# Layer 2's symmetric matrix: added by an accumulating DMA instead of VectorE

## What was changed

In layer 2 `stage_a` is no longer loaded. SyncE loads the transposed rows into `stage_t` as before; GpSimd waits for that load and issues a second transfer from the matrix itself into the same slot, which adds to what stands there. VectorE keeps only the addition of the 128 x 128 identity block, and waits for the accumulating transfer (`a_added`) before it. GpSimd's addition for slot 1 is gone as well.

```diff
-                if c == 3 and after_sums:
+                load_t()
+                if LAYER[c] == 1:
                     load_a()
-                    load_t()
-                else:
-                    load_t()
-                    if LAYER[c] < 3:
-                        load_a()
...
+            def add_transposed(c, n, j):
+                tiles_from, tiles = CHUNKS[c]
+                cols = slice(tiles_from * P, (tiles_from + tiles) * P)
+                pool.wait_ge(t_loaded[j], 16 * (QT * c + n + 1))
+                pool.dma_start(stage_t[:, j, :], adj_rows[4 * n + j][:, cols],
+                               accum_op=ALU.add).then_inc(a_added[j], 16)
...
             root_degrees(2)
-            symmetrise_early()
+            for j in range(4):
+                add_transposed(3, 0, j)
+            norm_x1(11, 1)
+            add_transposed(3, 1, 0)
+            norm_x1(12, 0)
             root_degrees(3)
-            for t in range(11, T):
-                norm_x1(t, t % 2)
+            add_transposed(3, 1, 1)
...
+            with pool.Fori(2, QT) as n:
+                for j in range(4):
+                    add_transposed(3, n, j)
+            with pool.Fori(0, QT) as n:
+                for j in range(4):
+                    add_transposed(4, n, j)
...
-            def symmetrise(c, n, j):
-                k = 4 * n + j
-                done = T * (c - 3) + k + 1
-                dve.wait_ge(t_loaded[j], 16 * (QT * c + n + 1))
-                dve.wait_ge(a_loaded[j], 16 * (QT * c + n + 1))
-                nc.vector.tensor_tensor(stage_t[:, j, :], stage_t[:, j, :], stage_a[:, j, :],
-                                        ALU.add).then_inc(sym_added, 1)
-                dve.wait_ge(sym_added, done)
+            def add_identity(c, n, j):
+                dve.wait_ge(a_added[j], 16 * (QT * (c - 3) + n + 1))
                 block_at = bass.ds((4 * (n % 2) + j) * P, P)
                 which = n // 2 if c == 3 else 1 - n // 2
                 nc.vector.tensor_tensor(stage_t[:, j, block_at], stage_t[:, j, block_at], two_i[:, which, :],
                                         ALU.add).then_inc(sym_ready, 1)
...
             split_lo(2, 3, 2)
-            symmetrise(3, 0, 0)
+            add_identity(3, 0, 0)
             split_lo(2, 3, 3)
```

More of the change, by code:

```diff
@@ L125, in quantised_gnn_block @@
         a_loaded = [sem(f"a_loaded{i}") for i in range(RING)]
+        a_added = [sem(f"a_added{i}") for i in range(RING)]
         wgt_loaded = [sem(f"wgt_loaded{i}") for i in range(KC)]
@@ L148, in quantised_gnn_block @@
         rows_summed = sem("rows_summed")
-        sym_added, sym_ready = sem("sym_added"), sem("sym_ready")
-        sym_early = sem("sym_early")
+        sym_ready = sem("sym_ready")
         tile_done, tile_read = sem("tile_done"), sem("tile_read")
@@ L197, in load_step @@
                 reused = c > 0 or not isinstance(n, int) or n > 0
-                after_sums = LAYER[c] == 1 or (c == 3 and isinstance(n, int))
                 def load_t():
@@ L206, in load_a @@
                 def load_a():
-                    if reused and after_sums:
+                    if reused:
                         sp.wait_ge(rows_summed, g - RING + 1)
@@ L241, in _ @@
             for c in range(1, len(CHUNKS)):
-                for j in range(4 if c == 3 else 0):
-                    load_step(c, 0, j)
-                with sp.Fori(1 if c == 3 else 0, QT) as n:
+                with sp.Fori(0, QT) as n:
                     for j in range(4):
@@ L335, in _ @@
             root_degrees(2)
-            symmetrise_early()
-            root_degrees(3)
-            for t in range(11, T):
-                norm_x1(t, t % 2)
+            for j in range(4):
[3 more added lines that the diff above has]
+            norm_x1(12, 0)
+            root_degrees(3)
+            add_transposed(3, 1, 1)
+            norm_x1(13, 1)
+            add_transposed(3, 1, 2)
+            norm_x1(14, 0)
+            add_transposed(3, 1, 3)
+            norm_x1(15, 1)
+            with pool.Fori(2, QT) as n:
[4 more added lines that the diff above has]
+                    add_transposed(4, n, j)
         @block.scalar
@@ L844, in _ @@
             add_x(13)
-            pass_symmetrised()
+            add_identity(3, 0, 1)
             add_x(14)
@@ L849, in _ @@
             split_z(1, 0)
-            symmetrise(3, 0, 2)
+            add_identity(3, 0, 2)
             stats_x1(11, 1)
@@ L853, in _ @@
             split_z(1, 1)
-            symmetrise(3, 0, 3)
+            add_identity(3, 0, 3)
             stats_x1(12, 0)
@@ L858, in _ @@
             split_z(1, 2)
-            symmetrise(3, 1, 0)
+            add_identity(3, 1, 0)
             stats_x1(13, 1)
@@ L863, in _ @@
             split_z(1, 3)
-            symmetrise(3, 1, 1)
+            add_identity(3, 1, 1)
             stats_x1(14, 0)
@@ L867, in _ @@
             split_z(2, 0)
-            symmetrise(3, 1, 2)
+            add_identity(3, 1, 2)
             stats_x1(15, 1)
@@ L871, in _ @@
             split_z(2, 1)
-            symmetrise(3, 1, 3)
+            add_identity(3, 1, 3)
             scale_z(11, T, 4)
@@ L876, in _ @@
                 if k < T - 1:
-                    symmetrise(3, *ahead(0, k, 1))
+                    add_identity(3, *ahead(0, k, 1))
                 if k + 3 < T:
@@ L880, in _ @@
                 if k >= T - 2:
-                    symmetrise(4, 0, k - T + 2)
+                    add_identity(4, 0, k - T + 2)
             for j in range(4):
@@ L888, in _ @@
                 else:
-                    symmetrise(4, *ahead(0, j, 1))
-            symmetrise(4, 1, 1)
+                    add_identity(4, *ahead(0, j, 1))
+            add_identity(4, 1, 1)
             with dve.Fori(1, QT - 1) as n:
@@ L893, in _ @@
                     split_lo(4, n, j)
-                    symmetrise(4, *ahead(n, j, 2))
+                    add_identity(4, *ahead(n, j, 2))
             for j in range(4):
@@ L897, in _ @@
                 if j < 2:
-                    symmetrise(4, QT - 1, j + 2)
+                    add_identity(4, QT - 1, j + 2)
             for c, finish in ((5, lo_u), (6, add_x1)):
```

## What the kernel has to compute

```python
h = relu(layernorm(x))
q = quantise(relu(quantise(h) @ quantise(weight)))       # small integers, times scalars
x = x + (adj @ q) * scalars                              # kernel: layer 1
h = relu(layernorm(x))
A = (adj + adj.T) * 0.5 + I
d = rowsum(A) ** -0.5
x = x + (adj @ (d[:, None] * A * d[None, :])) @ h
```

## Baseline

| what | us |
|---|---|
| median of three runs | 515.06 |
| span of the profiled execution | 515.8 |
| TensorE busy | 501.3 (97%) |
| VectorE busy | 273.3 (53%) |
| ScalarE busy | 202.5 (39%) |
| GpSimd busy | 62.9 (12%) |
| 31 VectorE adds of the two rings | 37.8 |

### Its profile

How to read it: one execution, slowest core, us unless ns; L and a number is a source line. 1 busy time by engine, 2 the same in 40 slices (tenths; PEclk the granted TensorE clock), 3 DMA queues, 4 the chain that set the end, 5 groups by cost and what they waited for, 6 DMA issues and landing times.

```text
span 515.8 us, 6990 instructions
## 1 busy us (share of the span) xinstructions
PE 501.3 (97%) x2209; PEld 397.2 (77%) x2215; DVE 273.3 (53%) x432; ACT 202.5 (39%) x344; POOL 62.9 (12%) x133
## 2 busy tenths in 40 slices
PE   6899999999998999999999999999999999999997
PEld 2467767888766888888888888888888888888885
DVE  6888886457647976566764454261212243212125
ACT  3677777776666354431611211342112112121120
POOL 3654520122402240000000000000000000000000
PEclk9999999999998999999999999999999999999999
DMA  8967578999888664655556654223232232232604
GB/s 272 358 191 278 191 209 253 322 336 236 225 209 296 227 228 167 213 190 178 192 201 194 213 166 159 83 91 113 81 107 97 81 119 85 90 113 81 211 34 163
DMA packets 32994, 93.55 MB, mean 181 GB/s; under 512 B 3792, under 2 KB 5840, under 8 KB 32976
## 3 DMA queue, kind: packets, MB, share of 16 engines
q1 hardware_dynamic: 32400, 92.29, 55.1%
q10 hardware_dynamic: 576, 1.05, 0.5%
HBM read 89.13 MB, written 4.19 MB: 181 GB/s over the span
## 4 chain that ended last, share of the span: by engine, by line
PE 67%; DMA 3%; DVE 2%; ACT 1%; issue 1%; SPq 0%; ACTq 0%
PE bank L963 67%; DMA stage_a<-in_adj 3%; DVE x_sb L651 1%; DVE w_lo L580 1%; ACT w_hi L389 0%; DVE w_lo L576 0%; SPq L204 0%; ACT y L404 0%; ACT w_hi L385 0%; ACT stage_a L396 0%; DVE bn L618 0%; SPq L209 0%; DVE mv L623 0%; ACT moving L410 0%; ACTq L380 0%
## 5 line engine op out<-in xcount | busy, mean ns | idle before, releaser
L963 PE MATMUL bank<-moving,w_hi 128*128 (+1 forms) x1280 | 418.7, 392 | 4.7 <-DVE w_lo L580 3.3
L963 PE MATMUL bank<-moving,w_lo 128*128 (+1 forms) x768 | 300.2, 391 | 0.0
L963 PEld LDWEIGHTS bank<-moving,w_hi 128*128 128x128 f32 x1280 | 240.8, 188 | 59.9 <-issue 4.2
L580 DVE TENSOR_TENSOR w_lo<-stage_t,w_hi 128x1024 fp32r<-128x1024 f32 (+3 forms) x110 | 117.9, 1072 | 213.5 <-ACT w_hi L389 213.0
L389 ACT ACTIVATE w_hi<-stage_t 128x1024 fp32r<-128x1024 f32 (+2 forms) x111 | 103.6, 934 | 263.3 <-PE bank L963 256.5
L963 PEld LDWEIGHTS bank<-moving,w_lo 128*128 128x128 f32 x768 | 144.8, 189 | 29.3
L396 ACT ACTIVATE stage_a<-stage_a 128x768 f32<-128x768 f32 (+2 forms) x48 | 36.6, 762 | 9.6 <-DMA stage_a<-in_adj 9.6
L601 DVE TENSOR_TENSOR stage_t<-stage_t,stage_a 128x1024 f32<-128x1024 f32 x31 | 37.8, 1218 | 0.9 <-DMA stage_t<-in_adj_t 0.9
L350 ACT ACTIVATE y<-x_sb,bias,rstd 128x512 f32<-128x512 f32 (+1 forms) x16 | 13.0, 813 | 14.3 <-POOL bias L281 14.2
L932 PE MATMUL bank<-wgt_q,xq_t 128*128 128x512 bf16 x59 | 15.6, 381 | 0.9 <-DVE wgt_q L704 0.4
L974 PE MATMUL bank<-two_i,ident 128*128 128x512 bf16 x34 | 11.8, 506 | 2.5 <-POOL two_i L264 2.4
(11 more groups left out here) (73 smaller groups left out, 179.5 us busy)
## 6 DMA issues: line engine op xcount, KB each, us to landing
stage_t<-in_adj_t SPq DMA_DIRECT2D x64, 512.0 KB, 3.7
stage_a<-in_adj SPq DMA_DIRECT2D x32, 512.0 KB, 4.8
stage_t<-in_adj_t SPq DMA_DIRECT2D x32, 320.0 KB, 4.9
stage_a<-in_adj SPq DMA_DIRECT2D x16, 448.0 KB, 5.9
stage_t<-in_adj_t SPq DMA_DIRECT2D x16, 384.0 KB, 5.1
stage_a<-in_adj SPq DMA_DIRECT2D x16, 384.0 KB, 4.9
x_sb<-in_x SPq DMA_DIRECT2D x16, 256.0 KB, 5.3
stage_a<-in_adj SPq DMA_DIRECT2D x16, 192.0 KB, 4.6
```

What stands on the lines that cost most here:

```text
L580: nc.vector.tensor_tensor(w_lo[:, j % 2, first:cols], stage_t[:, j, first:cols], w_hi[:, j % 2, first:cols].bitcast(F32), ALU.subtract).th ...
L963: mm = nc.tensor.matmul(bank[:, t % BANKS, :], w[:, i * P:(i + 1) * P], mov, start=(first and m == 0), stop=(last and m == len(passes) - 1))
```

## Expected

The prediction took TensorE to set the pace in layer 2, with added latency costing time only at the handover from layer 1: 515 + 4 = 519 us, from longer idle time and half clock, 80% range 514 to 530.

## Timing with the edit

Change in run time: +1.3%.

The kernel after takes 522.06 us, the median of four runs (519.71 to 523.51), where the kernel before takes 515.99 us beside it. The two medians are 6.1 us apart; the ratio taken over the runs is 1.0129, with a 95% interval of 1.0095 to 1.0163, which is 6.7 us slower (4.9 to 8.4). The profiled execution has a span of 518.0 us and is the fastest of the four (519.71 us). That of before, 515.8 us, is longer than 25 of the 26 executions of the kernel before that were timed beside the experiments (511.4 to 517.0 us), so the two traces show a difference of 2.2 us and not the full 6.7.

What follows compares the result with a forecast made beforehand.

Steps and rivals of the forecast that it cites:

- a loss at the handover from layer 1 to layer 2: Where layer 2 begins, TensorE waits longer for the first sum and runs longer at half clock; 4 us in all.
- VectorE's saving is worth nothing: In layer 2, removing 32 adds of 1.2 us from VectorE counts for nothing, since TensorE sets the pace.
- The chain fits the ring in steady state: In layer 2, load, GpSimd issue and accumulating transfer take 10 to 13 us, within the ring's three steps (16 us).
- the far side of the range: An accumulation beyond 16 us would starve each step of chunk 4; the range's slow end is 530 us.
- When the first sum is ready: Slot 0's sum at layer 2's start is ready at 162 to 164 us, against about 160 us before.
- The load itself: Slot 0's first load, without the second loads in the queue, lands near 155 us instead of by 158.3 us.
- VectorE's program order as the link to TensorE: At the handover VectorE waits for slot 0's sum with layer 1's last low part behind it; TensorE stands 2 to 4 us longer.
- the term for the idle time: At the handover from layer 1, TensorE stands 2 to 4 us longer, waiting behind VectorE.
- the clock's part: At the handover, a longer stretch of TensorE at half clock adds 1 to 2 us.
- The way to no loss, earlier row sums through an emptier queue: At the handover, layer 1's last row sums come early, today's 2.4 us loss goes, and the time is 514.5 us.

## Looking back

### Why the prediction was right, and where it was off

The forecast was 519 us (514 to 530), slower, by a loss at the handover from layer 1 to layer 2. The kernel took 522.06 us, 6.7 us more by the ratio (1.0129). The place and the direction were right; the loss was forecast at 4 us, and of the chances a time within 1% had 0.50 and the one that came, slower by over 1%, 0.45.

**The main cause** is the latency of the first sums of layer 2. Each was one VectorE add of 1.2 us over two loads that ran side by side; now it is a second transfer that starts only when the first has landed. At the first slot (the ring's buffer for layer 2's first step) the sum is there 6.6 us after the second transfer's issue in the trace of the change (issue 154.79 us, sum 161.39 us), and TensorE runs out of work. With the first four slots added the old way and the other 28 by accumulating transfers the kernel took 515.74 us beside 515.65 us for the kernel before; with only these four accumulating it took 522.14 us. With the first slot alone put back it took 517.49 us, ratio 1.0043. By the ratios that is about 4.5 us of the 6.7 for the first slot, 2.0 for the three after it, and 0.2 for the other 28; the intervals are 1.3 to 1.8 us wide to each side, so the 2.0 is hardly clear of the noise. The shares don't simply add up: the kernel before with the first slot alone accumulating took 524.15 us beside 515.60, 8.3 us more.

**VectorE's saving is worth nothing: right.** Its busy time fell by 37 us, and TensorE was busy for 328.00 of 328 us from 172 to 500 us in both kernels. With 28 of the 32 sums taken off VectorE and the first four left as they were, the time was that of before (515.74 us beside 515.65).

**The chain fits the ring in steady state: right.** The estimate was 5 to 7 us for the transfer, 10 to 13 us for the chain of load, issue and transfer, and 0.9 for the mean busy share of the DMA engines. The load lands after 4.6 us, the transfer after 7.8 (a little above the estimate), 12.4 us in sum of the medians, and the share is 0.86 to 0.89 between 200 and 320 us. The starvation of layer 2's steps that the far side of the range allowed for didn't come.

**When the first sum is ready: right.** 162 to 164 us was forecast; the trace of the change has 161.4 us, and two variants of it 162.9 and 163.4 us. The load itself came through by 154.8 us, as forecast (155).

**VectorE's program order as the link to TensorE: not needed for the loss.** The prediction had VectorE stand for the sum with layer 1's last low part behind it. That is what the trace shows, but with the wait moved behind that low part the kernel still took 521.04 us (1.0117): TensorE finished layer 1 at 159 us and then stood for 5.80 us ahead of layer 2. One step of ten products, 2.3 us at the full clock, is too little work to hide a wait of that length, whichever side of it the wait stands on. With the first slot put back the order did show: TensorE paused for 0.93 us inside layer 2, until a residual addition that stood behind the next slot's wait in VectorE's program had freed a bank.

**The size: too small by 2.7 us, in the term for the idle time as far as is known.** The sum had 2 to 4 us of idle time and 1 to 2 us of clock. In the profiled execution of the change TensorE is idle for 2.9 us more than before from 150 to 500 us (5.3 less 2.4), but that is the fastest of the four. Three variants with the same late sum were profiled in executions near their medians. With only the first four slots accumulating (loss 6.7 us) TensorE is idle for 7.8 us, 5.3 more than in the trace of before; with VectorE's wait moved (loss 6.0 us) for 6.3 us, 3.9 more; with the first slot alone accumulating (loss 8.3 us) for 9.1 us, 6.7 more. So the idle time was at the upper end of its term or beyond it. What is left of these losses, 1.4 to 2.1 us, is an estimate of the clock's part, from medians less single traces; it agrees with the forecast's 1 to 2 us, but the clock's part isn't measured. The mean granted clock of whole executions can't settle it: 13 of the kernel before have 0.9967 in the mean, the four of the kernel after 0.990, a difference worth 3.5 us of full clock at most over 520 us; but both traces have a second low stretch in it, at the start (0.91 over the first 20 us), beside the one at the handover (0.92 from 150 to 172 us in both).

**The way to no loss, earlier row sums through an emptier queue: not shown.** Layer 1's last row sum ran at 153.24 us in the trace of the change and at 154.68 us in that of before, and the pause ahead of layer 1's last step but one was 1.44 instead of 2.17 us. But with the second loads of layer 2's first four slots put back it ran at 152.25 us, and in the kernel before with the first slot alone accumulating at 152.41 us, both with no pause ahead of that step. So the late row sum of before may belong to the one execution that was profiled, which at 515.8 us is longer than 25 of 26 others of that kernel, and its 2.4 us of idle time need not be typical.

**Left open:** how much of the lost time is the addition in the transfer. With a second transfer that only overwrites, the kernel took 519.91 us (1.0056 to 1.0123), an interval that overlaps that of the change.

### What to carry to other kernels

An engine with room to spare can still stand on the critical path for the one moment when a pipeline has no depth: look at the first use after a change of stage, and not at the mean. A transfer that depends on another transfer belongs where the ring has run ahead; here 28 of 32 sums could be accumulating transfers at no measurable cost, and the first one alone, put into the kernel before, cost as much as the whole change. A profile is one execution of several: before a pause or a clock dip is sized from it, see where its time lies among the other runs. Here the one trace of before had a pause of 2.17 us that two variants with most or all of the same loads at that point did not have.

### What the runs showed of the hardware

An accumulating transfer takes 1.86 times the DMA engines' time of a plain one of the same size from the same queue (18.2% against 9.8% of about the same span for 16.78 MB), lands after 7.8 us in place of 4.8, and its issue holds GpSimd for 876 ns in place of 547. The Trainium skill, "Collectives: The Full Stack", section "The bandwidth ceiling: the fold count and why AG ≠ RS ≠ AR", says that a reduce-scatter is slower than an all-gather because its add needs two source reads where the copy needs one, and gives a measured ratio of 1.93 between the two. The 1.86 here is near it; no run here shows the reads.

Landing varied at least as much within a kind as between the kinds. The first accumulating transfer of the same 512 KB took 6.6, 8.5, 9.2 and 10.1 us from issue to sum in four kernels, one execution each, and the plain one in its place 5.8 us. What made the difference stays open: the mean busy share of the DMA engines from 155 to 165 us was 0.88, 0.82, 0.91 and 0.91 in these four. The Trainium skill, "DMA: Bandwidth & Descriptors", section "Anatomy of one DMA — SWDGE (gpsimd) path", has a fit of 2.0 us plus the bytes at 436 GB/s for a transfer from GpSimd, an estimate of 3.2 us for these 512 KB; the plain ones took 4.8 us in the median here, beside other loads.
